# A decoder layer with a scan and 32 experts: experts in the first block with a ring of 13, a planner that draws its durations, and row statistics on ScalarE

## The chip, the cores and the metric

One core of a Trainium2 chip. A core has TensorE (matrix multiply; weight loads are shown apart as PEld), VectorE (DVE), ScalarE (ACT), GpSimd (POOL), SyncE (SP, which here only issues DMAs) and 16 DMA engines. The metric is the device time of one execution in microseconds, the median of several runs.

## The reference, cut to what matters

Four batches of 512 tokens, 512 channels, all in float32. Three parts, each a residual branch on a normalised x.

```python
x = x + attn(layernorm(x), ...)              # latent of 64, causal softmax, one head
x = x + ssm(ctx_1024, z=layernorm(x), ...)   # conv, softplus, scan over 512 steps, gate silu(z)
x = x + ffn(layernorm(x), ...)               # 32 experts, 4 a token, plus a shared expert

# in ssm, for each of 512 channels and 16 states
state = state * exp(d[..., None] * A) + (d * u)[..., None] * b[:, None, :]
y     = einsum('bdn,bn->bd', state, c)

# in ffn: every expert takes at most 128 rows
h  = silu(einsum('ech,ehf->ecf', buf, w1)) * einsum('ech,ehf->ecf', buf, w3)
ob = einsum('ecf,efh->ech', h, w2)           # weighted and summed back into its tokens
```

`layernorm` is `(x - mean) / sqrt(var + 1e-5)` over a row of 512, without weights. There are three: the first before attention, the second before the gate of the scan part, the third before the experts.

## The kernel before, in words

**Two blocks.** The first block does everything up to the shared expert; the second, `expert_block` (lines 1527 to 1721), does the 32 experts. Between the two all engines meet.

**First block.** A batch is 4 tiles of 128 tokens or 4 groups of 128 channels. The loop that holds most of the work has 64 steps a batch (`STEPS` = 4 channel groups x 16 states), so 256 in all: ScalarE writes the decay exp(dt A) into one of two PSUM banks (`decay`, line 970), GpSimd multiplies the input (`scan_in_`, 771), VectorE scans (`scan`, 1283) and multiplies with C (`times_c`, 1292), TensorE broadcasts C (`c_bcast`, 1485) and sums the states (`state_sum`, 1494). Everything else is put between these steps: convolution and softplus (lines 1013 to 1056), attention (to `x1`, 1137, which adds the attention output from PSUM into the residual `base`), the gate (`g_norm`, `g_tanh`, `g_mul`, `g_T`, `y_gate`, `y_add`), the routing (`route`, `slots`), the scatter of the normalised rows to their experts' places in HBM (`scatter`, 759, 16 indirect DMAs a batch), and the shared expert (`ffn_*`, 1461, 1474, 1262 to 1275).

**Statistics.** For each normalisation VectorE does `bn_stats` on a tile (line 1064) and `bn_aggr` (1071), 16 tiles a normalisation. GpSimd makes the reciprocal root and minus mean times root (`rstd`, 710 to 713), a tile at a time for the first normalisation and four tiles at a time for the other two; ScalarE applies them (`normed`, 813).

**The order.** The order on each engine is written out by a planner that runs when the program is made (`schedule`, `place`, `latest_starts`). It has a table of durations (`COST`), of landing times of DMAs, and of what each job needs; it lists the jobs once by due times and then six times by latest starts of the trial before, and keeps the trial in which the last scatter ends first. SyncE's DMAs are jobs like the rest and are issued in that order, each behind its own wait. `early` loads experts 0 to 5 into the buffer `ex_w` when the last gate product is done (`ex_w` holds the scan's buffers before that), `early_rest` experts 6 and 7 after the shared expert's down weights of the last batch.

**Second block.** The buffer `ex_w` is a ring of `N_W` = 8 experts. For each expert SyncE loads its 128 rows (`ex_rows`, a ring of 4, line 1580) once the down product of the expert 4 before is done, and behind it the weights of expert e + 4 into the place of expert e - 4. TensorE turns the rows (1597), does gate and up (1607), turns h (1622) and does down (1632); gate and up of expert e + 1 are put around the turn of expert e. VectorE takes the weight and the token numbers from the rows (1677, 1680, 1683), does silu and product (1685, 1689) and copies the result out (1697). GpSimd adds it into the output in HBM with an indirect DMA (1710), 32 in all; each waits until the one before has landed, as two experts may add to the same token. Line 1683 writes the token numbers of expert e once add e - 4 has landed. The loops over the experts in the middle are hardware loops on all engines but SyncE and GpSimd.

## Time and profile before

| | |
|---|---|
| median of 3 runs | 1117.86 us (1116.53 to 1125.58) |
| profiled execution: its own time | 1118.33 us |
| its span, first to last instruction | 1115.8 us, mean granted TensorE clock 0.826 |
| TensorE matmul busy | 872.8 us (78%) |
| VectorE busy | 806.1 us (72%) |
| ScalarE busy | 443.1 us (40%) |
| GpSimd busy | 554.0 us (50%) |
| HBM read, written | 84.67 MB, 38.80 MB |

The times of the page come from one profiled execution, on the core's own clock from the first instruction. Busy time is the time in which an engine executes instructions; waits on semaphores and the issue of DMAs are not in it. A share of the whole span mixes stages, so the rows are to be read by stretch. In a row of a group, `x256` is the number of instructions, then busy time and the mean of one in ns, and behind the bar the idle time of the engine just before them with what ended it. A tile's name is that of the program without its number, and the buffers cut from `ex_w` (the scan's, among others) bear that name.

### The profile page before, as it was taken

The numbers are of one execution on the slowest core, as the hardware profiler recorded it, in microseconds if no ns is written. First come the engines' busy times: TensorE is split into PE (matmuls) and PEld (weight loads), VectorE is DVE, ScalarE is ACT, GpSimd is POOL, SyncE is SP. The second block draws the span as 40 slices with busy tenths as digits, with TensorE's granted clock in tenths as the row PEclk, the third lists the DMA queues.
The fourth block names the chain that finished last, engine by engine and source line by source line (L and its number), as shares of the span: only waits on it lengthen the run. The fifth ranks groups of instructions, "written<-read, shape, count | busy, mean of one in ns | idle before, by whom it ended". The sixth has DMA issues, their size and how long they took to land. (4 is left out here: it accounts for less than half of the span.)

```text
span 1115.8 us, 11670 instructions
## 1 busy us (share of the span) xinstructions
PE 872.8 (78%) x3258; PEld 486.4 (44%) x3258; DVE 806.1 (72%) x1481; ACT 443.1 (40%) x757; POOL 554.0 (50%) x514
## 2 busy tenths in 40 slices
PE   4585897558888786767989868879689698888892
PEld 1143644345554343544444446644354244334341
DVE  5389978999999979999699999999842132222231
ACT  2674448435653347554345653633120121111120
POOL 5486437644554667992168893636605011221232
PEclk8676666857899887975699976999879898999997
DMA  6540000000001113000011300011285298989943
GB/s 241 191 179 8 19 1 20 19 1 1 0 19 39 39 51 128 31 20 0 1 45 56 126 1 1 1 38 40 78 361 193 68 343 272 299 271 302 304 84 47
DMA packets 35709, 109.86 MB, mean 98 GB/s; under 512 B 7200, under 2 KB 7904, under 8 KB 31552
## 3 DMA queue, kind: packets, MB, share of 16 engines
q1 hardware_dynamic: 25920, 97.79, 23.9%
q0 software_dynamic: 9728, 11.37, 5.5%
q8 instruction: 25, 0.41, 0.1%
q14 instruction: 36, 0.29, 0.1%
HBM read 84.67 MB, written 38.80 MB: 111 GB/s over the span
## 5 line engine op out<-in xcount | busy, mean ns | idle before, releaser
L771 POOL TENSOR_TENSOR ex_w<-ex_w 128x512 f32<-128x512 f32 x256 | 332.1, 1314 | 213.2 <-DVE ex_w L1283 192.8
L1283 DVE TENSOR_TENSOR_SCAN ex_w<-bank,ex_w 128x512 f32<-128x512 f32 x256 | 303.8, 1212 | 6.6 <-ACT bank L970 2.3
L970 ACT ACTIVATE bank<-ex_w,a_neg 128x512 f32<-128x512 f32 x256 | 175.8, 690 | 218.6 <-DVE ex_w L1283 217.3
L1494 PE MATMUL bank<-cf,ex_w 128*128 128x128 f32 x1024 | 184.1, 313 | 3.5 <-DVE ex_w L1292 3.5
L1485 PE MATMUL bank<-bc_parts,cb 96*128 96x512 bf16 x256 | 114.8, 451 | 90.9 <-DVE ex_w L1292 90.8
L1494 PEld LDWEIGHTS bank<-cf,ex_w 128*128 128x128 f32 x1024 | 153.2, 165 | 48.2 <-issue 28.0
L1292 DVE TENSOR_TENSOR ex_w<-ex_w,bank 128x512 f32<-128x512 f32 x256 | 164.6, 675 | 9.1 <-PE bank L1494 8.8
L1710 POOL DMA_INDIRECT out<-ex_out,ex_token x32 | 49.4, 1542 | 199.9 <-DVE ex_token L1683 176.7
L1461 PE MATMUL bank<-xT,shw 128*128 128x512 f32 x256 | 128.6, 637 | 1.6 <-ACT xT L895 0.8
L1607 PE MATMUL ex_bank<-ex_w,ex_rowsT 128*128 128x512 f32 x256 | 125.8, 616 | 1.5 <-ACT ex_rowsT L1649 1.5
L1683 DVE CAST ex_token<-ex_rows 128x1 uint32<-128x1 f32 x32 | 4.9, 152 | 125.7 <-DMA out<-ex_out,ex_token 125.7
L759 POOL DMA_INDIRECT rows_dram<-rowx,slot_i x64 | 64.3, 1005 | 53.4 <-DVE slot_i L1257 38.2
L1485 PEld LDWEIGHTS bank<-bc_parts,cb 96*128 96x128 bf16 x256 | 27.4, 107 | 144.5 <-DVE ex_w L1292 131.7
L1461 PEld LDWEIGHTS bank<-xT,shw 128*128 128x128 f32 x256 | 48.6, 202 | 48.2 <-issue 45.0
L1607 PEld LDWEIGHTS ex_bank<-ex_w,ex_rowsT 128*128 128x128 f32 x256 | 47.7, 197 | 49.9 <-issue 49.9
L1474 PE MATMUL bank<-shw,turn_c 128*128 128x512 f32 x128 | 62.1, 622 | 1.6 <-DVE turn_c L1271 1.6
L1632 PE MATMUL ex_bank<-ex_w,ex_hT 128*128 128x512 f32 x128 | 60.3, 594 | 0.5 <-ACT ex_hT L1661 0.5
L1661 ACT COPY ex_hT<-ex_bank 128x256 f32<-128x256 f32 x32 | 12.0, 374 | 120.8 <-PE ex_bank L1622 120.8
L1013 DVE SCALAR_TENSOR_TENSOR ex_w<-upad,chn_w,ex_w 128x512 f32<-128x512 f32 x48 | 45.7, 952 | 7.5 <-ACT ex_w L823 6.6
L1335 PE MATMUL bank<-xr,inw 128*128 128x512 f32 x64 | 35.0, 689 | 7.0 <-DMA cb<-const_b 7.0
L1353 PE MATMUL bank<-bc_parts,cb 96*128 96x512 bf16 x64 | 28.6, 495 | 15.1 <-ACT ex_w L877 10.7
L877 ACT COPY ex_w<-bank 128x512 f32<-128x512 f32 x64 | 34.6, 596 | 14.1 <-PE bank L1353 14.0
(173 smaller groups left out, 1188.9 us busy)
## 6 DMA issues: line engine op xcount, KB each, us to landing
ex_w<-expert_w SPq DMA_DIRECT2D x32, 1536.0 KB, 8.0
shw<-shared_w SPq DMA_DIRECT2D x24, 512.0 KB, 3.9
rows_dram<-rowx SPq DMA_DIRECT2D x1, 8448.0 KB, 25.1
ex_rows<-rows_dram SPq DMA_DIRECT2D x32, 264.0 KB, 3.2
base<-x_in SPq DMA_DIRECT2D x4, 1024.0 KB, 6.4
xr<-x_in SPq DMA_DIRECT2D x16, 256.0 KB, 2.9
out<-base SPq DMA_DIRECT2D x16, 256.0 KB, 2.2
xr<-ctx_t SPq DMA_DIRECT2D x4, 512.0 KB, 4.0
```

Source lines behind the costliest of these rows:

```text
L759: nc.gpsimd.indirect_dma_start(out=rows_dram, out_offset=bass.IndirectOffsetOnAxis(ap=slot_i[:, j:j + 1], axis=0), in_=rowx[:, j // TOPK, ...
L771: nc.gpsimd.tensor_tensor(scan_in[:, k % N_DBU, :], dtu[:, c, :], b_all[:, n, :], ALU.mult).then_inc(S["scan_in"], 1)
L970: nc.scalar.activation(decay_ps[k % N_DA][:, :], dt_of(b, c), ACT.Exp, scale=a_neg[:, c, n:n + 1]).then_inc(S["decay"], 1)
L1283: V.tensor_tensor_scan(state[:, k % N_H, :], decay_ps[k % N_DA][:, :], scan_in[:, k % N_DBU, :], 0.0, ALU.mult, ALU.add).then_inc(S["scan" ...
L1292: V.tensor_tensor(state_c[:, k % N_HC, :], state[:, k % N_H, :], cb_ps[k % N_CB][:, :], ALU.mult).then_inc(S["times_c"], 1)
L1461: last = MM(ps[:, :], shw[:, f % 2, which, k * P:(k + 1) * P], xT[:, k, :], start=(k == 0), stop=(k == KD - 1))
L1474: last = MM(ps[:, :], hT[:, f, t * P:(t + 1) * P], sh_down[:, f * D:(f + 1) * D], start=(f == 0), stop=(f == KF - 1))
L1485: MM(cb_ps[k % N_CB][:, :], pick[:, NS + n:NS + n + 1].to_broadcast([96, P]), bc_parts[:, b % 2, :], start=True, stop=True).then_inc(S["c_ ...
L1494: ins = MM(y_ps[:, t * P:(t + 1) * P], src[:, t * P:(t + 1) * P], ident, start=first and t == 0, stop=last and t == TT - 1, is_transpose=True)
L1607: last = MM(hid_ps[j % N_X][:, :], rowsT[:, j % N_X, k * P:(k + 1) * P], wts[:, j, k * F2:(k + 1) * F2], start=(k == 0), stop=(k == KD - 1))
L1632: last = MM(down_ps[j % N_X][:, :], hT[:, j % N_X, k * P:(k + 1) * P], wts[:, j, KD * F2 + k * D:KD * F2 + (k + 1) * D], start=(k == 0), s ...
L1710: nc.gpsimd.indirect_dma_start(out=out, out_offset=bass.IndirectOffsetOnAxis(ap=tok[:, j % N_R:j % N_R + 1], axis=0), in_=ob[:, j % N_O, : ...
```

## The change

**Experts joined.** `expert_block` is gone; each engine's part stands at the end of its part of the first block, written out with constants, without hardware loops. TensorE turns rows 0, does gate and up of expert 0 and turns rows 1 before it waits for the last `ffn_add`. The first row loads are planned jobs (`rows`, four of them), after the last scatter has landed. GpSimd waits for all stores before the first add; VectorE's first copy out waits for the stores of three batches. The two constant loads of the second block are gone.

**Ring of 13.** `N_W` is 13. To make room, many buffers of the first block are cut from the ring's last five places and from a shared buffer `late`. `early` still loads six, `early_rest` now four (6 to 9), and a new job `late` loads 10 to 12 after the last down product of the shared expert and after the four row loads. In the stage of experts the rows of e and the weights of expert e + 9 are issued together, into the place of expert e - 4, as before.

**Statistics.** For the second normalisation (16 tiles) and the third in batches 0 to 2 (12 tiles) the statistics are two ScalarE passes with the accumulator: the first gives minus the mean, the second the sum of squared differences. Their full outputs go to the buffer that the normalised tile later fills, so the wait for this buffer moves from the normalisation to the first pass. The first normalisation, and the third of the last batch, stay on VectorE.

**Search.** Behind the first plan (now 8 repeats) come six rounds, each with every duration stretched by a factor drawn between 0.85 and 1.15; the ranks found are tried with the true durations and again twice. The plan kept is the one in which the later of the first row load and the last down product ends first.

**Constants.** The table of cosines is loaded apart, last of eight loads that the first block's constants now are (six before).

```diff
+N_W, N_R, N_X, N_O = 13, 4, 2, 4
+N_EARLY, N_GATED, N_FFN = 6, 10, 12
...
+    "act": {"x1_mean": 0.8, "x1_var": 0.95, "ln2_mean": 0.8, "ln2_var": 0.95, ...
...
-        "g_norm": [("x1_rstd", b, 0), ("g_mul", b - 1, i), ("wout", 0, 0)],
+        "g_norm": [("x1_rstd", b, 0)],
...
+        "x1_mean": [("x1", b, i), ("x1_rstd", b - 1, 0), ("g_mul", b - 1, i), ("wout", 0, 0)], "x1_var": [("x1_mean", b, i)],
...
+        "rows": [("scatter", B - 1, TT * TOPK - 1), ("ln2_T", B - 1, TT - 1)],
+        "late": [("ffn_down", B - 1, TT - 1), ("rows", B - 1, N_R - 1)],
...
-    best = trial = place(after, then, None)
-    for _ in range(JUSTIFIED):
-        ...
-        best = min(best, trial, key=lambda s: s[3][("scatter", B - 1, TT * TOPK - 1)])
-    return best
+    def ended_in(trial):
+        return max((trial[3][("rows", B - 1, 0)], trial[3][("ffn_down", B - 1, TT - 1)]))
...
+    found = justified(place(after, then, None), JUSTIFIED)
+    draw = np.random.default_rng(1)
+    for _ in range(ROUNDS):
+        for task in ENGINE:
+            STRETCH[task] = draw.uniform(0.85, 1.15)
+        ranks = [latest_starts(after, then, {j: e - LANDS.get(j[0], 0.0) for j, e in t[3].items()})
+                 for t in justified(place(after, then, None), 3)]
+        STRETCH.clear()
+        for rank in ranks:
+            found += justified(place(after, then, rank), 2)
+    return min(found, key=ended_in)
...
                 def early_rest(b, i):
-                    for e in range(N_EARLY, N_W):
+                    for e in range(N_EARLY, N_GATED):
                         load_expert(sp, e, e)
+                def load_rows(b, e):
+                    if e == 0:
+                        sp.wait_ge(scattered, 16 * TT * TOPK * B)
+                    if e >= N_R:
+                        sp.wait_ge(down_done, e - N_R + 1)
+                        sp.wait_ge(ids, e - N_R + 1)
+                    sp.dma_start(rows[:, e % N_R, :], rows_dram[bass.ts(e, CAP), :]).then_inc(r_in[e % N_R], 16)
+                def late_experts(b, i):
+                    sp.wait_ge(*done("ffn_down", B - 1, TT - 1))
+                    for e in range(N_GATED, N_W):
+                        load_expert(sp, e, e)
...
+                for e in range(N_R, E):
+                    load_rows(B, e)
+                    if e - N_R + N_W < E:
+                        load_expert(sp, e - N_R + N_W, (e - N_R) % N_W)
...
+                def mean_of(minus_mean, src, t, to, task):
+                    nc.scalar.activation(to, src, ACT.Identity, scale=-1.0 / D,
+                                         accum_out=minus_mean[:, t:t + 1]).then_inc(S[task], 1)
+                def squares_of(squares, src, minus_mean, t, to, task):
+                    nc.scalar.activation(to, src, ACT.Square, bias=minus_mean[:, t:t + 1],
+                                         accum_out=squares[:, t:t + 1]).then_inc(S[task], 1)
...
+                pool.wait_ge(stored, 16 * TT * B)
+                for e in range(E):
+                    pool.wait_ge(down_copy, e + 1)
+                    pool.wait_ge(ids, e + 1)
+                    if e:
+                        pool.wait_ge(added, 16 * e)
+                    nc.gpsimd.indirect_dma_start(...)
...
-        expert_block(nc, stack, ex_w, w_in, load_expert, const_f, out, rows_dram)
```

## Rows read from the trace of the kernel before

**Rows 1.** The page's chain that ended last: shares of the span by line.

```profile
DMA out<-ex_out,ex_token 17%; PE ex_bank L1607 1%; DVE ex_token L1683 0%; DMA ex_rows<-rows_dram 0%; PE ex_bank L1597 0%; PE ex_bank L1632 0%; POOL out L1710 0%; ACT ex_rowsT L1649 0%; SPq L1573 0%; SPq L1572 0%; DVE ex_w L1677 0%; PE ex_bank L1622 0%; POOLq L1709 0%; DVE ex_weight L1680 0%; POOLq L1710 0%
```

**Rows 2.** Stretches: start:end, length, each engine's busy time, granted clock, DMA.

```profile
core 0: us, PE busy (x) PEld busy (x) DVE busy (x) ACT busy (x) POOL busy (x), PEclk, DMA share, GB/s
50.00:805.00 755.00, 597.88 (x2467) 356.95 (x2466) 695.75 (x1157) 371.46 (x614) 462.50 (x426) 0.79 0.11 37
892.00:1060.00 168.00, 145.70 (x433) 68.67 (x431) 43.88 (x140) 32.26 (x72) 33.93 (x22) 0.97 0.89 298
1060.00:1116.00 56.00, 35.39 (x108) 16.75 (x106) 12.96 (x39) 7.86 (x18) 15.42 (x10) 0.86 0.38 65
```

**Rows 3.** Waits of VectorE, 50 to 805 us: us in total, times, longest.

```profile
DVE base L1137 <- PE bank L1419: 11.8, 7, 2.8
DVE ex_w L1283 <- ACT bank L970: 2.3, 4, 0.8
```

**Rows 4.** VectorE: four tiles' statistics in order of time; the groups of a scan step.

```profile
805.67 2.47 DVE L1064 BATCH_NORM_STATS2 st<-base 128x6 f32<-128x512 f32 x4
808.06 0.36 DVE L1071 BATCH_NORM_AGGREGATE mv<-st 128x2 f32<-128x6 f32 x4
...
L1283 DVE TENSOR_TENSOR_SCAN ex_w<-bank,ex_w 128x512 f32<-128x512 f32 x256 | 303.8, 1212 | 6.6 <-ACT bank L970 2.3 <-issue 1.8 <-POOL ex_w L771 1.2
L1292 DVE TENSOR_TENSOR ex_w<-ex_w,bank 128x512 f32<-128x512 f32 x256 | 164.6, 675 | 9.1 <-PE bank L1494 8.8
```

**Rows 5.** VectorE in order of time at residual sums of batches 0 and 2.

```profile
155.73 1.61 DVE L1137 SCALAR_TENSOR_TENSOR base<-bank,prec,base 128x512 f32<-128x512 f32 x2 [2.48 <-PE bank L1419]
...
538.50 0.75 DVE L1137 SCALAR_TENSOR_TENSOR base<-bank,prec,base 128x512 f32<-128x512 f32 x1 [1.09 <-PE bank L1419]
...
547.27 0.75 DVE L1137 SCALAR_TENSOR_TENSOR base<-bank,prec,base 128x512 f32<-128x512 f32 x1 [2.77 <-PE bank L1419]
```

**Rows 6.** Groups of ScalarE: busy, mean ns, idle before.

```profile
L970 ACT ACTIVATE bank<-ex_w,a_neg 128x512 f32<-128x512 f32 x256 | 175.8, 690 | 218.6 <-DVE ex_w L1283 217.3 <-DVE ex_w L1050 0.7
L849 ACT ACTIVATE cth<-ex_w 128x512 f32<-128x512 f32 x16 | 10.1, 630 | 5.1 <-DVE ex_w L1018 3.7 <-DVE ex_w L1013 1.2
...
L872 ACT ACT_TABLE_LOAD x4 | 5.1, 1283 | 0.1
...
L921 ACT ACTIVATION_READ_ACCUMULATOR turn_c<-bank,nmax 128x1 f32 x16 | 3.1, 196 | 0.0
```

**Rows 7.** Between the blocks, in order of time, of several engines.

```profile
852.52 13.97 PE L1474 MATMUL bank<-shw,turn_c 128*128 128x512 f32 x32 [0.90 <-DVE turn_c L1271]
...
859.55 0.97 POOL L759 DMA_INDIRECT rows_dram<-rowx,slot_i  x1 [0.31 <-issue]
...
872.74 18.32 SPq L1580 DMA_DIRECT2D ex_rows<-rows_dram  x5
...
875.77 1.09 PE L1597 MATMUL ex_bank<-ex_cid,ex_rows 128*128 128x128 f32 x4 [9.28 <-DMA ex_rows<-rows_dram]
```

**Rows 8.** Expert loads 0 to 5, then 6 and 7: issue, and time to landing.

```profile
L475 SPq DMA_DIRECT2D ex_w<-expert_w x6: 430/482/943, 804.9 to 808.1; - x6
...
DMA to landing us min/median/max: 8.6/17.4/25.2
...
L475 SPq DMA_DIRECT2D ex_w<-expert_w x2: 428/430/432, 852.0 to 852.5; - x2
...
DMA to landing us min/median/max: 8.9/10.6/12.4
```

**Rows 9.** Chain in order of time: adds 1, 15, 23, 31, 32. TensorE: rows turned of two experts.

```profile
892.29 7.03 DMA out<-ex_out,ex_token
...
1003.05 8.84 DMA out<-ex_out,ex_token
...
1060.04 4.64 DMA out<-ex_out,ex_token
...
1103.01 4.41 DMA out<-ex_out,ex_token
...
1108.28 1.54 POOL out L1710
...
1079.68 0.60 PE L1597 MATMUL ex_bank<-ex_cid,ex_rows 128*128 128x128 f32 x4
...
1085.49 0.60 PE L1597 MATMUL ex_bank<-ex_cid,ex_rows 128*128 128x128 f32 x4
```

507 lines of the change are left out of this document (249 added, 258 removed).

## The prediction

> **What bounds the kernel now.** I started with the chain of waits that ended last [rows 1]: 17% of the span, some 190 us, is one kind of link, the DMA that adds an expert's rows into the output. Each add waits for the one before it, so from the first add on the chain counts adds and nothing else. The stretches come next [rows 2]: from 50 to 805 us VectorE is busy 695.75 of 755 us, no other engine above 80%, and from 892 us to the end the stage of adds runs with DMA 89% busy while weights are still loading, and 38% after that. So there are three stages with three limits: a front bound by VectorE, a middle (805 to 892 us) that is a chain of latencies with TensorE and DMA taking turns, and the adds. What VectorE waits for in the front [rows 3] is mostly TensorE, above all the attention output that the first residual sum needs, 11.8 us in 7 waits; for the decay that ScalarE writes it waits 2.3 us in 4. The rest of its 59 us without work is spread in small gaps.
>
> **The statistics.** Four statistics take 2.47 us and four aggregations 0.36 us [rows 4], so a tile costs VectorE 0.71 us with overlaps taken out. The change drops 16 tiles of the second normalisation and 12 of the third: 28 x 0.71 = 19.9 us of VectorE. Not all of that is time won. In batches 0 and 2 the residual sums stand in waits of 1.1 to 2.8 us for TensorE [rows 5], and the statistics stand beside them; taken away, those 8 tiles leave longer waits. I count 20 tiles at 0.71, **-14 us**; the bounds are 0 (all gaps stay) and -20.
> Added on ScalarE are two passes a tile. One with a constant scale takes 0.63 us, one with a per-row scale 0.69, and reading the accumulator 0.20 [rows 6]: 0.83 + 0.89 = 1.72 us a tile, 48 us in all. They lie beside VectorE: ScalarE waits 217 us for the scans to free its two decay buffers [rows 6]. A scan step is 1.21 + 0.67 = 1.88 us of VectorE [rows 4] against 0.69 of decay, a slack of 1.2 us a step, and with two buffers one pass of 0.83 or 0.89 fits between two decays. I take 0; if every pair stood in one gap it would be 28 x (1.72 - 1.2) = +15 us. Behind each pass on ScalarE stand the decays, and behind them the scans. The wait for the reciprocal root moves from the aggregations to the second pass, about 1 us later per batch; the normalised rows are not needed before the gate's transposes, so that is 0. The last batch's third normalisation, which is on the path, stays on VectorE, and GpSimd's root has one small operation less, 0 too, since GpSimd works 462 of these 755 us [rows 2].
> Here a rule of the Trainium skill speaks against the change: the page "ScalarE: Activation LUTs", Rules for kernel authors, wants plain multiplies and adds on VectorE, not on ScalarE. Per tile the rows agree with it, 1.72 against 0.71 us; but the time comes from the engine that is full, and that is VectorE.
>
> **The search.** The planner now chooses among several times as many orders, by its own end time. Its room is the 59 us in which VectorE does nothing [rows 2], part of it latency that no order removes. No row prices a plan. I take **-4 us**, near zero since the durations of the plan are not those of the chip; bounds -15 (a quarter of the gaps) and +15 (the gaps grow by as much).
>
> **The join.** Now the last scatter is issued at 859.55 and TensorE's last down product ends at 866.5, but the second block starts only when all engines are through the first and the stores have landed: the first rows are issued at 872.74 and TensorE starts at 875.77 [rows 7]. Removed are the wait of all engines, two small constant loads and their issue. Added before the rows on SyncE's queue are two more experts (four in place of two, 1.5 MB each), and the first add now waits for all stores, as the start of the whole second block did before. Without anything in the way the rows could be issued when the last scatter has landed, at about 864 (an estimate: 0.97 us on GpSimd and the 3.0 us that a row load takes to its use), and TensorE could start at 867 (3.0 us from issue to use, as now), -8.8. But the two experts issued at 852.0 and 852.5 landed after up to 12.4 us, so at about 865, and six issued together at 805 landed one behind the other, 8.6 to 25.2 us after issue [rows 8]: 3.3 us apart besides 0.6 of issue, about 3.9 us each. Two more reach to 865 + 7.8 = 872.7, and rows queued behind them come to about 874: **-1.5 us**, and this is the row that I go by; bounds -9 and +3 (rows a little behind where they are now, if the late scatters are slowed too). The three experts of the new late load are issued behind the rows and hide below the first expert's compute; their weights are read ten experts later. SyncE issues them in 1.3 us, with nothing urgent queued behind.
>
> **The adds.** First add 892.29, the 23rd at 1060.04, the last at 1108.28 [rows 9]. Up to 1060.04 weights are loading: 22 periods of 7.62 us; after it 9 of 5.36. From 1003.05 to 1060.04, past the crowded start, it is 8 periods of 7.12. In the ring of 8, experts 8 to 31 are loaded beside adds, 24; in the ring of 13 experts 13 to 31, 19. The order in which a place comes free is as before (the down product of the expert in it). So five periods change from loaded to clean: 5 x (7.12 - 5.36) = **-8.8 us**; bounds 0 and 5 x (7.62 - 5.36) = -11.3. TensorE needs 5.81 us an expert [rows 9], more than 5.36, but it runs about four experts ahead when the loads end: the 9 or so experts it then has left are 52 us beside 13 adds, 70 us. So the adds still end last. The last adds take 4.4 us each from issue to landing. The Trainium skill, "DMA: Bandwidth & Descriptors", Queues, rings and completion order, says that a DMA engine serves its queue rows in turn, a packet from each; taken at its full size that would double an add beside a load, an estimate of 4.4 us more a period, and the term would be -22. The rows show 1.8 us more and decide. The wait chain of the adds itself is not touched: waits for register values become constants, 0.
>
> **Sum.** -14 - 4 - 1.5 - 8.8 = -28.3 us on the profiled execution's own 1118.33 (span 1115.8 and 2.5 around it), so 1090.0. The median of the runs is 1117.86, 0.5 below it; that is inside what separates runs, and I say 1090.
>
> **The rivals.**
> (a) Everything at its full size: all 20 us of statistics, a plan better by 12, rows not queued behind weights (-9), -11 for the adds: -52, 1066; with two of these four, about 1074. For it: VectorE is 92% busy. Against: rows 8 and the latency waits. Chance 0.14.
> (b) The adds keep their pace because the late loads crowd the first ones (the crowded start just moves): term 4 is 0, 1099. Chance 0.11.
> (c) The search does not do what it says: the new plan is worse on the chip, VectorE's idle time grows from 59 to 80 us, and the sum is 1090 + 4 + 21 = 1115, no change. For it: no row ties the plan's time to the chip's. Chance 0.09.
> (d) Slower: ScalarE becomes the late one. Place: the decays behind the new passes. Price: if each pair holds up the scans by its whole 1.72 us, 28 x 1.72 = 48 us on top of 1090, so 1138. It decides from 28.3 / 28 = 1.0 us a pair, which is above the 0.5 us of rows 6 and 4 (1.72 less 1.2). Against: only 2.3 us of waits for the decay today [rows 3]. Chance 0.04.
> (e) Slower by tables: the squares need another activation table than the exponentials. Today a load of a table takes 1.28 us and happens around the logarithm only [rows 6]. Two loads a pair would be 2.57 + 1.72 - 1.2 = 3.1 us x 28 = 87 on 1090, so about 1177. The Trainium skill, "ScalarE: Activation LUTs", Table sets, lists copy, identity and abs, not square, among the fillers that are in every set. Copies, identities and absolutes need no load in these rows, and a square is as cheap. Chance 0.02.
>
> **The numbers.** The forecast has 0.60, its own range 1078 to 1104 (terms near their bounds do not all fall together). A measurement of this kernel tells 1% from no change, about 11 us. Faster by over 1% are the forecast, (a) and (b): 0.85. Within 1%: (c), 0.09. Slower: (d) and (e), 0.06. The range takes in (b) and most of (a), 1067 to 1107, and leaves out (c), (d), (e) and the far end of (a).
>
> **What would show it.** Statistics: the group of 32 statistics of the residual is 4, and VectorE's busy time up to the last gate falls by 20 us while that point moves from 805 to about 787; if it moves less, the waits for the attention output have grown. ScalarE: waits of the scan for the decay stay below 5 us; more is (d), and table loads above 9 are (e). Join: rows land 7 to 8 us after TensorE's last down product, with weights in flight until then; if TensorE starts within 2 us, the -1.5 is wrong and -9 right. Adds: some 13 periods of 5.4 at the end in place of 9. The forecast is wrong if the front ends after 795, or if the distance from the first add to the end stays at 223 us.

## The result, and the profile after

The changed kernel takes 1114.37 us (median of 16 runs, 1106.73 to 1124.57) against 1122.18 for the kernel before run beside it (16 runs): a ratio of 0.9915, 95% interval 0.9891 to 0.9939. That is 0.6 to 1.1% faster, where 28 us (2.5%) were predicted; 1114 lies outside the range of 1067 to 1107. The profiled execution took 1114.55 us with a span of 1112.8, close to the median, whereas the profiled execution of before (1118.33) lies 3.9 below the median of its kernel in these runs. So the traces show 3.0 us of span, the medians some 8; the rest is spread between runs. In all ratios of this document executions more than 1.5% longer than the fastest of their kernel are left out (here 1124.57), the medians include them.

The page's chain of waits still ends in the adds, and for the first time names the shared expert's weights beside them; compare [rows 1].

```profile
DMA out<-base,ex_token 17%; PE bank L1650 2%; DMA ex_w<-shared_w 2%; POOL ex_w L868 2%; PE bank L1663 1%; DMA out<-base 1%; DMA rows_dram<-ex_w,slot_i 1%; DVE ex_w L1442 1%; POOL rows_dram L856 1%; DVE ex_w L1451 1%; PE bank L1683 1%; PE bank L1674 0%; DVE ex_token L1483 0%; POOL ex_w L815 0%; DVE ex_w L1300 0%
```

The stretches, against [rows 2]: start:end, length, busy time of each engine, granted clock, DMA share.

```profile
50.00:805.00 755.00, 611.11 (x2515) 369.87 (x2515) 686.78 (x1115) 414.09 (x736) 463.72 (x424) 0.79 0.13 45
...
892.00:1060.00 168.00, 148.04 (x438) 69.88 (x437) 44.84 (x143) 32.61 (x73) 35.48 (x23) 0.97 0.81 246
1060.00:1112.00 52.00, 28.51 (x85) 13.20 (x83) 9.92 (x29) 6.13 (x14) 12.36 (x8) 0.83 0.36 55
```

VectorE and ScalarE, against [rows 4, 6]: the last batch's statistics in order of time, the group of scans, then the two new passes and the reads of their accumulators.

```profile
788.64 2.47 DVE L1234 BATCH_NORM_STATS2 st<-base 128x6 f32<-128x512 f32 x4
...
L1442 DVE TENSOR_TENSOR_SCAN ex_w<-bank,ex_w 128x512 f32<-128x512 f32 x256 | 303.0, 1207 | 3.1 <-POOL ex_w L868 1.2 <-ACT bank L1112 0.6
...
L942 ACT ACTIVATE ex_w<-base,sums 128x512 f32<-128x512 f32 x28 | 19.9, 713 | 0.1
L937 ACT ACTIVATE ex_w<-base 128x512 f32<-128x512 f32 x28 | 17.5, 624 | 1.4 <-DVE base L1314 0.6 <-DVE base L1296 0.3
...
L937 ACT ACTIVATION_READ_ACCUMULATOR ex_w<-base 128x1 f32 x28 | 5.3, 189 | 0.0
L942 ACT ACTIVATION_READ_ACCUMULATOR ex_w<-base,sums 128x1 f32 x28 | 5.3, 188 | 0.0
```

The front did what was predicted: the last statistics start at 788.64, not 805.67, which is -17.0 for -18. The passes cost 0.81 and 0.90 us (0.83 and 0.89 predicted), scans wait 0.6 us in all for the decay, and there are 9 table loads as before. VectorE's wait for the attention output, against [rows 3], is no longer than it was:

```profile
DVE base L1296 <- PE bank L1608: 10.2, 8, 3.0
```

**Where the 17 us went.** First SyncE's own order in the two kernels: before, the shared expert's two loads go ahead of the six expert loads.

```profile
803.56 0.81 SPq L651 DMA_DIRECT2D shw<-shared_w  x2
804.42 0.43 SPq L662 DMA_DIRECT2D out<-base  x1
804.89 3.70 SPq L475 DMA_DIRECT2D ex_w<-expert_w  x6
```

After, they go behind them, with how long they take to land:

```profile
787.86 3.10 SPq L507 DMA_DIRECT2D ex_w<-expert_w  x6
791.99 3.00 SPq L729 DMA_DIRECT2D out<-base  x2
795.64 0.82 SPq L718 DMA_DIRECT2D ex_w<-shared_w  x2
...
L718 SPq DMA_DIRECT2D ex_w<-shared_w x2: 339/388/437, 795.6 to 796.0; - x2
...
DMA to landing us min/median/max: 22.2/22.7/23.2
```

Before, the same two loads landed within 5.2 us, and TensorE waited 0.80 us for ScalarE, not for them:

```profile
L651 SPq DMA_DIRECT2D shw<-shared_w x2: 340/386/431, 803.6 to 803.9; - x2
...
DMA to landing us min/median/max: 4.3/4.8/5.2
...
815.97 3.75 PE L1461 MATMUL bank<-xT,shw 128*128 128x512 f32 x4 [0.80 <-ACT xT L895]
```

And TensorE after, in order of time, the last two lines to be read against [rows 7]: the first of the shared expert's gate and up products, its down products, then the first expert's rows.

```profile
818.03 11.98 PE L1650 MATMUL bank<-ex_w 128*128 128x512 f32 x24 [14.27 <-DMA ex_w<-shared_w]
...
848.51 13.97 PE L1663 MATMUL bank<-ex_w 128*128 128x512 f32 x32 [0.90 <-DVE ex_w L1430]
870.69 1.12 PE L1708 MATMUL bank<-cf,late 128*128 128x128 f32 x4 [8.21 <-DMA late<-rows_dram]
```

Before, the shared loads landed 4.8 us after issue; now 22.7, since 9.2 MB stand ahead of them. TensorE waits 14.27 us, and its last shared down product ends at 862.5 instead of 866.5: of 17.0 us, 4.0 are left. Six large loads ahead of the small ones that TensorE needs next: this is called the trap from here on. The early loads wait for the last gate product of VectorE (L1306), the shared loads for the last FFN down products of batch 2 on TensorE (L1663). In the changed kernel these stand so, VectorE first, then TensorE:

```profile
787.13 0.69 DVE L1306 SCALAR_TENSOR_TENSOR bank<-late,bank 128x512 f32<-128x512 f32 x1 [0.88 <-PE bank L1546]
```

```profile
786.86 8.75 PE L1663 MATMUL bank<-ex_w 128*128 128x512 f32 x20
```

The gate is through at 787.8 and releases 9.2 MB; the down products end at 795.6, and the shared loads come 7.8 us too late. The Trainium skill, "DMA: Bandwidth & Descriptors", Queues, rings and completion order, says that on each DMA engine the descriptors of a queue are consumed in ring order; the 22.7 us for 0.5 MB agree.

The rest of the ledger. The join adds 1.1: TensorE starts the first expert at 870.69, 5.1 earlier than in [rows 7]. The time from the last down product to the rows is now a wait for the last scatter, which shares the DMA engines with the four expert loads issued just before it; the chain in order of time:

```profile
854.71 13.00 DMA rows_dram<-ex_w,slot_i
867.72 0.33 SPq L756
```

It landed 13.0 us after its issue (6.6 in the kernel before, with two expert loads ahead). Only then could the first row load be issued, and that one landed in 2.9 us: the rows did not stand in the queue behind the weights. The first add comes at 889.02, only 3.3 earlier, because the last stores stand behind the three late expert loads; the stores' landing, then GpSimd at the first add:

```profile
L729 SPq DMA_DIRECT2D out<-base x4: 430/432/439, 868.1 to 873.6; - x4
...
DMA to landing us min/median/max: 3.3/5.6/14.5
```

```profile
889.02 1.59 POOL L883 DMA_INDIRECT out<-base,ex_token  x1 [33.34 <-DMA out<-base]
```

The adds take 213.5 us from first to last against 216.0 in [rows 9], and from the last add's issue to the span's end it is 10.2 us against 7.5. -3.3 - 2.5 + 2.7 = -3.1: the span's 3.0.

### The profile page after: what moved, and what is told of

The parts are those of the page before. It is cut to its first block and busy times, and to the rows that moved or that the text cites. A ratio compares the mean times of both kernels' runs of the same rounds, so it can differ in the third digit from the quotient of the medians.

```text
span 1112.8 us, 11552 instructions
## 1 busy us (share of the span) xinstructions
PE 876.7 (79%) x3258; PEld 491.7 (44%) x3258; DVE 793.1 (71%) x1425; ACT 479.8 (43%) x869; POOL 553.6 (50%) x507
## 5 line engine op out<-in xcount | busy, mean ns | idle before, releaser
L1683 PE MATMUL bank<-cf,ex_w 128*128 128x128 f32 x1024 | 188.4, 318 | 3.4 <-DVE ex_w L1451 3.4
L1674 PE MATMUL bank<-late,cb 96*128 96x512 bf16 x256 | 117.5, 462 | 78.2 <-DVE ex_w L1451 78.0
L1683 PEld LDWEIGHTS bank<-cf,ex_w 128*128 128x128 f32 x1024 | 154.5, 167 | 52.6 <-issue 34.2
L883 POOL DMA_INDIRECT out<-base,ex_token x32 | 49.4, 1545 | 199.0 <-DVE ex_token L1483 143.3
L1650 PE MATMUL bank<-ex_w 128*128 128x512 f32 x256 | 127.2, 632 | 21.6 <-DMA ex_w<-shared_w 14.3
L1718 PE MATMUL bank<-ex_w,late 128*128 128x512 f32 x256 | 126.3, 618 | 1.5 <-ACT late L1127 1.5
L856 POOL DMA_INDIRECT rows_dram<-ex_w,slot_i x64 | 64.2, 1003 | 67.7 <-DVE slot_i L1416 52.5
L1650 PEld LDWEIGHTS bank<-ex_w 128*128 128x128 f32 x256 | 48.8, 201 | 73.6 <-issue 61.6
L1718 PEld LDWEIGHTS bank<-ex_w,late 128*128 128x128 f32 x256 | 47.8, 197 | 49.9 <-issue 49.9
L1663 PE MATMUL bank<-ex_w 128*128 128x512 f32 x128 | 60.4, 609 | 2.5 <-issue 1.6
L1745 PE MATMUL bank<-ex_w,late 128*128 128x512 f32 x128 | 60.3, 594 | 0.5 <-ACT late L1140 0.5
L1546 PE MATMUL bank<-cf,ex_w 128*128 128x128 f32 x232 | 42.2, 314 | 19.1 <-ACT ex_w L922 8.7
L1175 DVE SCALAR_TENSOR_TENSOR ex_w<-late,chn_w,ex_w 128x512 f32<-128x512 f32 x48 | 46.0, 958 | 6.8 <-ACT ex_w L932 6.0
L1546 PEld LDWEIGHTS bank<-cf,ex_w 128*128 128x128 f32 x232 | 30.8, 160 | 38.3 <-issue 19.5
L1524 PE MATMUL bank<-ex_w 128*128 128x512 f32 x64 | 34.0, 665 | 10.0 <-DMA cb<-const_b 6.9
```

The costliest lines, as they stand in the source:

```text
L856: nc.gpsimd.indirect_dma_start(out=rows_dram, out_offset=bass.IndirectOffsetOnAxis(ap=slot_i[:, j:j + 1], axis=0), in_=rowx[:, j // TOPK, ...
L1546: last = nc.tensor.transpose(ps[:, k * P:(k + 1) * P], src(k), ident)
L1650: last = MM(ps[:, :], shw[:, f % 2, which, k * P:(k + 1) * P], xT[:, k, :], start=(k == 0), stop=(k == KD - 1))
L1663: last = MM(ps[:, :], hT[:, f, t * P:(t + 1) * P], sh_down[:, f * D:(f + 1) * D], start=(f == 0), stop=(f == KF - 1))
L1674: MM(cb_ps[k % N_CB][:, :], pick[:, NS + n:NS + n + 1].to_broadcast([96, P]), bc_parts[:, b % 2, :], start=True, stop=True).then_inc(S["c_ ...
L1683: ins = MM(y_ps[:, t * P:(t + 1) * P], src[:, t * P:(t + 1) * P], ident, start=first and t == 0, stop=last and t == TT - 1, is_transpose=True)
```

## The experiments

Ratios are to the kernel before, run beside each. All medians of this study's kernels:

| kernel | median us | ratio, 95% interval |
|---|---|---|
| changed kernel | 1114.37 | 0.9915 (0.9891 to 0.9939) |
| shared loads first | 1108.35 | 0.9870 (0.9827 to 0.9912) |
| stores first | 1113.18 | 0.9908 (0.9878 to 0.9939) |
| both, two early | 1100.70 | 0.9809 (0.9767 to 0.9850) |
| ring of 8 in the changed kernel | 1111.78 | 0.9891 (0.9852 to 0.9931) |
| no loads beside adds | 1080.77 | 0.9632 (0.9584 to 0.9679) |
| statistics alone | 1139.92 | 1.0156 (1.0116 to 1.0196) |
| search alone | 1138.29 | 1.0153 (1.0103 to 1.0203) |
| statistics alone, early loads behind shared | 1119.87 | 0.9956 (0.9928 to 0.9984) |
| search alone, early loads behind shared | 1118.37 | 0.9953 (0.9929 to 0.9977) |
| mended: early in two parts | 1099.84 | 0.9790 (0.9751 to 0.9830) |
| mended, statistics also on VectorE | 1119.50 | 0.9953 (0.9930 to 0.9975) |
| mended, no search | 1121.52 | 0.9994 (0.9974 to 1.0014) |
| mended, another draw | 1107.62 | 0.9817 (0.9766 to 0.9868) |
| mended, ring of 8 | 1107.93 | 0.9876 (0.9844 to 0.9908) |
| mended, early 4, 2 and 3 | 1097.49 | 0.9784 (0.9753 to 0.9815) |

**1. Shared loads first.** Only SyncE's order is changed:

```
 ORDER, BANK, BEFORE, ENDS = schedule()
+ORDER["sp"].remove(("early", B - 1, 0))
+ORDER["sp"].insert(ORDER["sp"].index(("shared", B - 1, 1)) + 1, ("early", B - 1, 0))
```

> The changed kernel with one SyncE job moved: the six early expert loads of the last batch are issued behind the first two shared-expert loads instead of before them; nothing else. Theory A (the shared loads stood behind the six expert loads in one queue, landed after 22.7 us instead of 4.8 and held TensorE for 14.3 us): TensorE starts the shared expert at about 804 instead of 818, its last down product ends at about 849 instead of 862.5, the first add comes 12 to 14 us earlier, and the time falls from 1114 to about 1101. Rival B (the middle is set by the routing chain, the shared expert only fills TensorE's time): the wait goes, but scatters and first add move by less than 4 us, 1110 to 1114.

TensorE in order of time, columns as above:

```profile
804.31 12.45 PE L1652 MATMUL bank<-ex_w 128*128 128x512 f32 x24
...
826.63 16.66 PE L1652 MATMUL bank<-ex_w 128*128 128x512 f32 x32 [6.00 <-DMA ex_w<-shared_w]
844.19 13.97 PE L1665 MATMUL bank<-ex_w 128*128 128x512 f32 x32 [0.90 <-DVE ex_w L1432]
862.90 1.12 PE L1710 MATMUL bank<-cf,late 128*128 128x128 f32 x4 [4.74 <-DMA late<-rows_dram]
```

The shared expert starts at 804.31, 13.7 us earlier than in the changed kernel, with no wait. Two smaller ones follow: the second half of the shared weights now stands behind the six loads, and the rows behind the four that come after. The median gains 6 us, where theory A had 13; the profiled first add is 9 earlier (879.83), in the shortest of six executions. The ratios, 0.9870 and 0.9915, have intervals that overlap a little; what the trace settles is the wait and its cause.

**2. Stores first.** The late expert loads go behind the last store.

```
+ORDER["sp"].remove(("late", B - 1, 0))
+ORDER["sp"].insert(ORDER["sp"].index(("store", B - 1, TT - 1)) + 1, ("late", B - 1, 0))
```

> The changed kernel with one SyncE job moved: the late load of experts 10 to 12 is issued behind the last store instead of before it. Theory A (the first add waits for the last store, which stood behind three expert loads and landed after 14.5 us): the store lands by about 877, the first add goes out when the first result is copied, at 886.4 instead of 889.0, and the time falls by 2.6 us, to about 1112. Rival B (the adds are paced by the loads, so an earlier first add only meets more loads): first add earlier, end unchanged, 1114.

From the first rows turned on TensorE to the first add it is now 16.1 us in place of 18.3, so the wait for the stores is gone (this profile is of the longest of eleven executions, so its times are compared within it). The median moves by 1 us, inside the intervals: with the trap in the middle still there, this edit by itself buys nothing that can be told.

**3. Both, and two early experts in place of four.**

```
-                    for e in range(N_EARLY, N_GATED):
+                    for e in range(N_EARLY, 8):
...
-                    for e in range(N_GATED, N_W):
+                    for e in range(8, N_W):
```

> Both moves together, and only two experts (6 and 7) are loaded behind the shared expert's down weights; 8 to 12 are loaded behind the last store. Theory A (queue order is what ate the gain; the last scatter took 13.0 us to land beside four expert loads): 14 us from the shared loads, 2.6 from the stores, and the rows are issued about 5 us sooner after the last scatter than in the changed kernel; first add at about 867 instead of 889, time about 1092 if the adds keep their 213 us to the end, though the five late loads may crowd the first adds for 3 to 6 us: 1092 to 1098. Rival B (the middle has another chain): 1105 or more.

TensorE at the join:

```profile
857.77 0.60 PE L1712 MATMUL bank<-cf,late 128*128 128x128 f32 x4
859.13 3.67 PE L1722 MATMUL bank<-ex_w,late 128*128 128x512 f32 x8 [0.77 <-ACT late L1131]
```

It goes from the last down product to the rows without a wait; the first add is at 871.79, 20.5 us earlier than before, and the median, 1100.70, is between theory A and rival B. Read the second line as well: eight products take 3.67 us, while in the changed kernel, after 8 us of waiting, they take 5.15. The granted clock is 1.00 (the level of 2.4 GHz) in one case and 0.70 on the mean in the other, which begins at 0.50, the level of 1.2 GHz.

**4. Ring of 8 in the changed kernel.** Experts 6 and 7 early, none late, the places and counts of the ring by 8 (`N_RING = 8` for `N_W` at the load, the wait and the two matmul operands).

> The changed kernel with a ring of 8 experts in the same memory: only experts 6 and 7 follow the shared expert's down weights, no late load, and expert e + 4 is issued with the rows of e. Theory A (each expert load beside the adds lengthens one period): 22 to 23 long periods in place of 17, mean about 7.4, then 9 short ones of about 5.5; the stage from first to last add grows from 213.5 by 5 x 2 = 10 us, while the first add comes about 4 us earlier (rows not behind four loads, stores not behind three): time about 1120. Rival B (the long periods come from the pace at which rows and weights are asked for and not from their number; the stage takes the same): stage 211 to 216 us, time 1108 to 1112.

With the ring of 8 the stage of adds is 219.3 us in place of 213.5, but the first add comes at 884.44 in place of 889.02: the ring of 13 earns 5.8 us in the stage, and its five more early loads cost at least 4.6 ahead of it. In this profile the last statistics also start 3.6 us later (792.19); counted from the last down product, the first add comes after 17.7 us in place of 26.5, so the five loads cost 8.9 there. With two expert loads for four behind the down weights the last scatter lands after 6.8 us, and TensorE waits 1.9 us for the rows, not 8.2. Theory A had the stage and the time too long, rival B the time right and the stage too short. In the changed kernel the ring is worth nothing measurable.

**5. No loads beside the adds.** The loads of experts 13 to 31 and the waits for them are taken out; these experts then compute with weights of others, so the kernel leaves out their own.

```
-                    if e - N_R + N_W < E:
-                        load_expert(sp, e - N_R + N_W, (e - N_R) % N_W)
...
-                        pe.wait_ge(w_in[e % N_W], 16 * (e // N_W + 1))
+                        pe.wait_ge(w_in[e % N_W], 16)
```

> The changed kernel without the expert loads beside the adds: experts 13 to 31 use the weights that lie in their ring place from the first round (their products are left out in so far). Theory A (the loads are what makes a period long): all periods at 5.3 to 5.9 us after the first two or three, which the three late loads may still lengthen; the stage takes 31 x 5.7 = 177 to 182 us instead of 213.5 and the time is 1078 to 1084. By it one load beside the adds costs (213.5 - 179) / 19 = 1.8 us. Rival B (the periods are set by TensorE and the token hand-over as much): the stage stays above 195 us.

The stage is 177.7 us, so 19 loads cost 35.8 us, 1.9 each, against the 1.76 of the prediction. The stretch of that kernel, columns as for [rows 2]:

```profile
890.00:1070.00 180.00, 171.78 (x528) 83.37 (x526) 58.35 (x178) 39.08 (x88) 48.42 (x32) 0.98 0.51 87
```

TensorE is busy 171.78 of 180 us: without loads the period is TensorE's, 5.8 us, and not that of an add.

**6 and 7. The halves alone.** The kernel before, its own blocks and ring, with only the statistics (its planner unchanged) or only the search.

> The kernel before with the statistics change alone (28 tiles in two ScalarE passes), the old planner, two blocks, ring of 8. Theory A (my term: 20 of 28 tiles at 0.71 us are time won): the last batch's third statistics start at about 791.5 instead of 805.7, and the time falls by 14 us, ratio 0.987. Rival B (the search brought most of the 17 us by which the front became shorter): start at 800 or later, ratio 0.995 or more. Rival C (what one plan gives is chance: plans differ by several us whatever is removed): start anywhere from 785 to 800, and the order of the shared loads and the early expert loads, decided by which job ends first, can take 14 us back as in the changed kernel; then TensorE waits for the shared weights after 805.

> The kernel before with the search alone (stretched durations, 8 repeats), chosen by the end of the last scatter, all else as before. Theory A (my term: the search brings 4 us): the last batch's third statistics start at about 802 instead of 805.7, ratio 0.996. Rival B (the search is worth most of the front's 17 us): start below 795, ratio 0.99 or less. Rival C (worse on the chip than in the plan): start above 806, ratio over 1.

Each alone is 1.5% slower (two of the six executions of the search alone took 1147 and 1157 us; the other four have a median of 1136.07). The line that says why, from the statistics alone; the other has 17.29 us in the same place:

```profile
834.95 3.75 PE L1504 MATMUL bank<-xT,shw 128*128 128x512 f32 x4 [18.37 <-DMA shw<-shared_w]
```

The trap is not a matter of the joined block. Three new orders of the front sprang it, two of them in the kernel with two blocks; the planner did not keep the shared loads ahead, where they happened to be before.

**8 and 9. The halves alone, early loads behind the shared ones.** Four early loads behind the first pair of shared loads, two behind the second (the expectations say four and four; experts 6 and 7 stay behind the down weights):

```
+SP.remove(("early", B - 1, 0))
+SP.insert(SP.index(("shared", B - 1, 1)) + 1, ("early", B - 1, 0))
+SP.insert(SP.index(("shared", B - 1, 3)) + 1, ("early", B - 1, 1))
...
-                    for e in range(N_EARLY):
+                    for e in range(4 * i, min(4 * i + 4, N_EARLY)):
```

> The kernel before with the statistics on ScalarE and the old search, as in the run with the statistics alone (1139.9 us, first add 915.5), but the first eight expert loads stand behind the second half of the first shared load pair and behind the fourth, four each, so that no shared load waits behind them. Theory A (the 18.37 us wait of TensorE for shared_w was a wait behind expert loads): that wait is under 6 us, the last product of the shared expert ends 9 to 14 us earlier than 889.4, the median is 1126 to 1132: even so slower than before, because the last statistics still start near 807. Rival B (VectorE, late by its own order, is what TensorE then waits for): the wait goes and is taken over by waits for VectorE or ScalarE, the median stays at 1136 to 1140.

> The kernel before with the search over stretched durations alone (1138.3 us, first add 901.5, statistics at 800.7, TensorE waits 17.29 us for shared_w), with its first eight expert loads placed behind the shared loads, four and four, as in the run beside it. Theory A (what the search gains in the front, about 5 us, comes through once no shared load stands behind expert loads): wait under 6 us, last product of the shared expert 10 to 14 us earlier, first add at 887 to 892, median 1115 to 1126. Rival B: the order of the search is worse in the middle for other reasons too (it waits for VectorE or ScalarE instead), first add after 896, median 1130 or more.

Both gain by it, 20 us by the medians (18 for the search, if the two long executions are left out), and neither trace has a wait for `shared_w` any more: that is the trap's price, shown twice. What each half is worth by itself is then 4 and 6 us by the medians. Where these lie is not shown: the last statistics start at 807.03 and 808.38 here, not before the 805.67 of the kernel before, and the first adds at 891.63 and 892.70, as before (892.29). The kernel before with the loads in these places was not run, so a part may be theirs. My expectation of 1126 to 1132 for the first was too pessimistic: its last shared product ends 23.7 us earlier, not the 9 to 14 us I allowed.

**10. Mended: early loads in two parts.** On the changed kernel, the same places for the loads as in 8 and 9 (experts 0 to 3, then 4 to 7), expert 8 behind the shared down loads, 9 to 12 behind the last store.

> The third kernel of the first job (shared loads first, late load behind the stores), with the early load cut in two: experts 0 to 3 behind the first two shared loads, 4 to 7 behind the second two, 8 behind the down weights, 9 to 12 behind the last store. Theory A (queue order): TensorE no longer waits 5.9 us at the second half of the shared expert (its weights stood behind six expert loads), first add at about 866 instead of 871.8, four late loads instead of five crowd the first adds, 0 to 3 us less: time 1092 to 1095 if the third kernel is 1100.7. Rival B (the DMA engines are full in this stretch whatever the order): first add within 2 us of 871.8, time 1099 or more.

1099.84: as fast as experiment 3, as rival B had it, with the first add at 873.72. The 5.9 us at the second half of the shared gate and up weights are gone, but TensorE now waits 9.06 us for the down weights, behind four expert loads. The next kernels start from this one, since no large wait for the shared gate and up weights is left in it.

**11. Statistics also on VectorE.** Same order of work; VectorE does the 28 pairs again, into memory that nothing reads.

```
 tasks[task](b, i)
+if task == "x1":
+    again(b, i, "x1", b, i)
+if task == "y_add" and i == CH - 1 and b < B - 1:
+    for t in range(TT):
+        again(b, t, "y_add", b, CH - 1)
```

> The best arrangement so far (both load orders mended), its order of work fixed, with one thing added: VectorE does again the 28 BATCH_NORM_STATS2 and 28 BATCH_NORM_AGGREGATE that the change took from it (after each x1, and after the last gated addition of the batches 0 to 2), into spare memory that nothing reads; ScalarE keeps its two passes. The prediction charged these instructions at 28 x (0.617 + 0.09) = 19.8 us of VectorE in the stretch that it bounds. Theory A (VectorE bounds the front, so its work is paid in full): the last batch's third statistics start 18 to 22 us later than the 789.08 of the kernel it is built from, the median is 1115 to 1122 against 1099.8. Theory B (the removed work lay largely in gaps of VectorE, and the 17 us of the front came mostly from the order that the search found): statistics 4 to 12 us later, median 1103 to 1112. Theory C (nothing: below 2 us) would mean that ScalarE's or TensorE's chain sets the front under this order.

The last statistics, and the group of added ones:

```profile
811.74 2.47 DVE L1242 BATCH_NORM_STATS2 st<-base 128x6 f32<-128x512 f32 x4
...
L1250 DVE BATCH_NORM_STATS2 spare<-base 128x6 f32<-128x512 f32 x28 | 19.5, 695 | 1.0
...
L1251 DVE BATCH_NORM_AGGREGATE spare<-spare 128x2 f32<-128x6 f32 x28 | 5.1, 182 | 1.0
```

24.6 us busy and 2.0 idle (the added pair does not overlap as the original did, so it is a little dearer than the 19.8 removed) move the last statistics from 789.08 to 811.74, 22.7 us, and the median by 19.7, as theory A said. Under this order VectorE's work is paid in full.

**12. No search.**

```
-JUSTIFIED, ROUNDS = 8, 6
+JUSTIFIED, ROUNDS = 8, 0
```

> The best arrangement so far (both load orders mended, 1099.8 us, statistics at 789.1, first add 873.7) with the rounds of the search over stretched durations set to none: the planner takes its best order with the durations as they stand. Joined block, ring of 13 and statistics on ScalarE stay. Theory A (the search adds, once the statistics are off VectorE, what it adds without them, 5 us or somewhat more): last statistics at 793 to 800, median 1104 to 1111. Rival B (the statistics and the join alone give all of it): median 1098 to 1102. Rival C (without the search the removed VectorE work buys nothing, as in the run with the statistics alone under the old planner, whose last statistics started at 807): statistics at 803 to 810, median 1114 to 1121.

Rival C: with statistics, join, ring and mended loads, but the best order that the planner comes to without drawn durations, the time is that of the kernel before (0.9994). The stretch from 50 to 780 us, first of this kernel, then of the changed one:

```profile
50.00:780.00 730.00, 587.27 (x2381) 350.95 (x2381) 656.06 (x1069) 403.63 (x717) 441.48 (x407) 0.78 0.11 38
```

```profile
50.00:780.00 730.00, 588.24 (x2413) 355.08 (x2414) 674.63 (x1089) 407.75 (x725) 456.17 (x414) 0.79 0.11 37
```

The third engine's column is VectorE. It stands idle 74 us without the search and 55 with it. The kernel before has 674.89 busy in that stretch, 55 idle. So taking 20 us of work from VectorE made 19 us of new waits, most of them small, for example (no search, then changed kernel):

```profile
DVE ex_w L1458 <- PE bank L1690: 7.9, 8, 2.9
...
DVE ex_w L1449 <- ACT bank L1119: 3.2, 6, 1.2
```

```profile
DVE ex_w L1451 <- PE bank L1683: 5.1, 4, 3.5
...
DVE ex_w L1442 <- ACT bank L1112: 0.6, 2, 0.4
```

**13. Another draw.** `default_rng(2)` for `default_rng(1)` in the search.

> The best arrangement so far with another seed of the search's random draw (2 for 1), nothing else. The order by which all engines work is therefore another one of the same family. Theory A (the durations that the search plans with are close enough to the chip's that any draw it settles on gives about the same): last statistics within 4 us of 789.1, median 1096 to 1104. Rival B (a plan's rank on the chip is in part luck, by several us each way, as the two halves of the change suggest, which are each slower alone and faster together): statistics 6 to 14 us later, median 1106 to 1118, which is as large as the whole gain of the change.

The numbers lie between the two theories: statistics at 796.69, 7.6 us later, in the longest of the six executions; the median is 8 us above, but the intervals of the ratios 0.9817 and 0.9790 overlap. Nine profiles of kernels here with the first draw's order on VectorE have their last statistics at 788.0 to 795.4, so one profile at 796.7 does not separate the draws. The search is worth something with either draw (0.9994 without it); whether this much is partly luck stays open.

**14. Ring of 8 on the mended kernel.** The edit of experiment 4, with experts 0 to 7 early.

> The best arrangement so far with a ring of 8 expert places in the same memory: experts 0 to 7 loaded early, none of 8 to 12 in advance; from then on expert e + 8 is loaded into the place that e leaves. In the changed kernel the same edit changed the time by about nothing (1111.8 for 1114.4; stage of the adds 219.3 for 213.5 us, first add 884.4 for 889.0), because five more loads stood in the way of rows and stores. Here they stand behind the last store. Theory A (the ring is worth the 5.8 us of the stage, and costs nothing ahead of it any more): stage 220 to 222 for 215.7, first add within 1.5 us of 873.7, median 1103 to 1107. Rival B (the five loads crowd the first four adds, at 11 us each, by as much as they save later, so the ring is worth nothing): stage within 2 us of 215.7, median 1098 to 1101. Rival C (the prediction's 8.8 us and more): stage 224 or more, median 1108 to 1112.

First add 873.49 (873.72 with 13), stage 219.0 (215.7). The profiles give the ring 3.3 us, the medians 8.1, the ratios 0.9876 less 0.9790, 0.0086 of 1121, 9.6 us with some 5 either way. The two profiles are of the longest of five and the second shortest of six executions, and the runs stem from different chips, so the ratios are the fairer measure. It is worth something, and the 8.8 predicted is possible; the size isn't settled.

**15. Early loads 4, 2 and 3.** In experiment 10 TensorE still waits 9.06 us for the shared down weights. Two expert loads move behind them.

```
-                    for e in range(4 * i, 4 * i + 4):
+                    for e in range(4 * i, 4 + 2 * i):
...
-                    for e in range(8, 9):
+                    for e in range(6, 9):
```

> The best arrangement so far, in which TensorE still waits 9.06 us at 843 for the last two shared loads, with four experts' loads ahead of them by 2: between the second and the third shared pair stand two expert loads (experts 4 and 5) for four, and experts 6, 7 and 8 go behind the shared down loads. Theory A (the wait is for the two moved loads, 1.5 MB each at the 370 to 430 GB/s of that stretch, 3.7 to 4.2 us each): wait 1 to 3 us, first add 866 to 869 if the rows do not wait for the three loads moved, median 1093 to 1097. Rival B (given back: the rows from memory, issued at 854, stand behind the three): rows wait 3 to 6 us longer, first add 871 to 875, median 1098 to 1102.

The down weights' landing in experiment 10, then here, then TensorE at the rows here:

```profile
L732 SPq DMA_DIRECT2D ex_w<-shared_w x2: 327/328/328, 827.3 to 834.1; - x2
...
DMA to landing us min/median/max: 10.2/13.0/15.8
```

```profile
L732 SPq DMA_DIRECT2D ex_w<-shared_w x2: 327/328/328, 826.1 to 833.0; - x2
...
DMA to landing us min/median/max: 4.1/5.8/7.6
```

```profile
851.89 1.11 PE L1715 MATMUL bank<-cf,late 128*128 128x128 f32 x4 [4.04 <-DMA late<-rows_dram]
```

The 9.06 us are gone, 4 come back at the rows, the first add is at 868.50. The rows' own load landed in 2.9 us; it could be issued only when the last scatter had landed, 8.8 us after its issue. Median 1097.49, the best of all, by 2 us that the intervals do not separate. The wait was for the loads ahead, not for a place that came free late: the down weights are issued 1.1 us earlier, and land 6 to 8 us sooner after their issue.

## Why the prediction was wrong

**The front, predicted -18, measured -17.0: right in sum, wrong in its parts, and the sum by luck.** "I count 20 tiles at 0.71, -14 us" treated the statistics as time that comes off the full engine, and "The search ... I take -4 us, near zero" as a small extra. The runs show that the two depend on each other. The last statistics start at 807.0 with the statistics alone (twice), at 800.7 and 808.4 with the search alone, at 805.2 with all but the search, and at 788 to 795 with both; before, at 805.7. Under the final order the 28 pairs, put back, cost 19.7 us (experiment 11); without the search the same removal is worth nothing (experiment 12) or 4 us (8). And the search is worth 22 us once the statistics are gone (12 against 10) and 6 before (9). These prices are of medians, one order each, and a share of the smaller ones may be that of the loads' new places. What the search does is turn freed VectorE time into an earlier end; without it, the freed time stays as waits. The upper end of my bounds for the statistics (-20) and my lower one (0, "all gaps stay") are both real kernels.

**The costs on ScalarE: right.** 1.71 us a tile for 1.72 predicted, hidden; rivals (d) and (e) fell by the 0.6 us of waits and the 9 table loads.

**The join, predicted -1.5: here is the step that failed.** "Added before the rows on SyncE's queue are two more experts", and the remark on the late loads, were all that I asked about SyncE's queue. I let the middle move with the front, as if it were a fixed length behind the last statistics. But this length contains loads, and which load stands ahead of which follows from the order that the search was free to change. The early expert loads were freed earlier relative to the shared ones, went ahead, and took back 13 of the 17 us; experiment 1 gives 13.7 us of start back by moving one item in SyncE's order, experiments 8 and 9 give 18 to 20. The wait for all stores, "as the start of the whole second block did before", was costed at nothing too; the late loads "with nothing urgent queued behind" had the stores behind them, 2.2 us at the first add. The -1.5 itself came out at -1.1, but not as I had summed it. I let the rows queue behind the weights, to 874; in fact the weights in flight held up the last scatter, 13.0 us for 6.6, and the rows were issued behind it, at 867.72. That slowed scatter stands in the prediction only as what could make its upper bound. With two expert loads there for four TensorE waited 1.9 us (experiment 4), where the kernel before has 9.3 us from the last down product to the rows: with less in the way the join would have been worth some 7 us.

**The adds, predicted -8.8, measured -2.5: the size.** The count was right: 22 long periods became 17, 9 short ones 14. A load costs 1.9 us beside adds (experiment 5), 1.76 assumed. But the pace was not kept. The first four periods take 36.0 us together, 39.5 before, so the start isn't to blame here; the 13 long ones behind it take 7.60 us each, where the 18 before took 7.13, 13 x 0.48 = 6.2, and the short ones 5.62 for 5.36, 14 x 0.26 = 3.6. That makes -8.8 - 3.5 + 6.2 + 3.6 = -2.5. The clean period is TensorE's 5.8 us once its lead is used up, as experiment 5 shows, and in the changed kernel TensorE is busy 61.88 of the 62 us from 1024 to 1086; I wrote that it "needs 5.81 us an expert, more than 5.36" and still priced five more of them at 5.36. Why the long ones got longer is open. Rival (b) has about this size, but its crowded first adds are not what made it; with the late loads behind the stores and little else in the way, as in experiment 10, the first three periods do all take over 10 us (11.1, 11.2 and 10.3). Mended, the ring is worth 3 to 10 us (experiment 14).

**What nobody's sum held:** +2.7 us from the last add to the end of the span. Every kernel here with one block shows 10.2 to 10.6; those with two show 7.5 to 8.0. The last add has landed by then and no engine shows work. Why the joined block ends later is open; I tried nothing on it.

The rivals: (c), "1115, no change", has the right number and the wrong reason. It said that the plan would be worse on the chip by more idle VectorE; the plan was good on VectorE and bad on the queue that it did not weigh. The mended kernels, 1097 to 1101, are where the predicted mechanism leads when no load is in the way: 22 to 24 us faster than before, for 28 predicted.

## What to carry to other kernels

When a stage ends earlier, write down the queue of each DMA issuer from there on, in the new order, and ask for each small urgent load what large one now stands ahead; a 0.5 MB load cost 18 us more behind six of 1.5 MB. Work taken off a full engine is time only if the order of all engines is made anew for it: try the removal with and without the new order, and add the removed work back as a test of what it is worth. Here the search was worth 22 us on top of the statistics, and each alone 4 to 6 us, so neither should be judged from its run alone.

## What was not expected of the hardware

- A 0.5 MB load landed 22.2 to 23.2 us after issue behind six of 1.5 MB on the same queue, and 4.3 to 5.2 us when issued ahead of them; the store of 0.25 MB took up to 14.5 us behind three.
- After 8 us of waiting TensorE took 5.15 us for eight 512-column products at a mean granted clock of 0.70, and 3.67 us at 1.00 when it went on without that wait (experiment 3). There the mended wait gave back 1.5 us more than itself.
- The indirect DMA that scatters rows, issued by GpSimd, landed 13.0 us after its issue beside four loads of 1.5 MB that SyncE had issued 4 to 7 us before, 6.6 and 6.8 us beside two, and as little as 2.1 us in the same traces.
- One order of work can differ by several us in the front from run to run: nine profiles with one order on VectorE have their last statistics at 788.0 to 795.4, and the search alone had its last statistics at 800.7 in one profile, and at 808.4 in the profile of experiment 9, whose VectorE order is the same. A single profile does not price an edit of 5 us.
- The squares with a per-row bias and an accumulator took 0.71 us of ScalarE and 0.19 for the read, without any table load.
